# The residual of the last stage as an identity matmul, its gate folded into the weights, its result copied by ScalarE

## The chip, the cores and the metric

The kernel runs on one core of one Trainium2 chip. The metric is the device time of one execution in microseconds. In profile rows PE is TensorE (PEld its weight loads), ACT is ScalarE, DVE is VectorE, POOL is GpSimd and SP is SyncE, which here only issues DMAs.

## The reference

Eight sequences of 128 tokens with 128 channels go through two blocks. Each block adds a gated mixer and a gated feed-forward part to `x`:

```python
x = x + tanh(g_xattn[0]) * birwkv(layernorm(x), ctx, ctx, w, u)          # two scans over the tokens
x = x + tanh(g_ffn[0])   * moe(layernorm(x), ...)                        # 8 experts, top 2, capacity 320
x = x + tanh(g_xattn[1]) * xattn(layernorm(x), ctx, ctx, ...)            # 16 heads of 8 channels, over the heads of a token
x = x + tanh(g_ffn[1])   * lora_ffn(layernorm(x), W1, b1, W2, b2, scale)
```

The change is in the last line. `lora_ffn` is, with `m1` and `m2` products of even and odd tokens of the sequence itself (4 pairs each):

```python
h   = gelu(x @ W1.T + scale * einsum('bsd,bhd->bsh', x, m1) + b1)        # 512 hidden
out = h @ W2.T + scale * einsum('bsh,boh->bso', h, m2) + b2
```

## The kernel before, in words

There is no loop over stages. Each engine has two written lists of steps, `..._HEAD` and `..._TAIL`, and does them in that order; semaphores join the engines. A step is written `name:tile` (or `name:tile:half`, in the head `name:expert`). An engine that waits for one step holds all that stands behind it.

The head holds the scans, the norms, the routing and the expert loop. For expert `e`, PE does `gather:e` (one-hot matmuls), `up:e` (four blocks of three matmuls, L1066 to L1068), `down:e` (L1195) and `back:e` (transposes, L1203). ACT does `high:e` (a cast, L637), `up:e` (four gelus, L644) and `down:e` (L652). The blocks of `up` go round three PSUM banks, `work`, and a block waits until ACT has emptied the bank (`bank_free`). After the last expert POOL fetches rows by indirect DMA (L429), two for each tile.

The tail has one tile per sequence, and the steps of eight tiles are interleaved. The second block's attention: `join` (DVE), `stat3` (moments on ACT), `root3` (a power on POOL, L414), `turn3` and `query` (PE), `eprod` (DVE, L979), `esum` and `eback` (PE), `soft1`, `soft2` (DVE) around `exp` (ACT, L683), `vprod` (DVE, L1013), `vsum` (PE, L1243), `vcopy` (ACT), `wo` (PE), `square` (ACT), `var` (PE, L1256), `stat4` (the variance plus epsilon, read from PSUM, DVE, L1019), `root4` (POOL), `x3` (DVE, L1024). Its residual sum is `x3`.

The last stage proper: `stat5` (ACT), `root5` (POOL), `norm5` (DVE, L1029), `turn5`, `lora`, `up1` (PE), gelu in two halves (ACT, L718), `down1` (PE, L1295, into the PSUM tile `Y5` and 16 columns beside it), `lowT`, `low` (small steps between ACT and PE), `join1` (PE, L1310, adds the rank-4 part and the bias row to `Y5`), and `out` (DVE, L1036): `x = Y5 * gate + x3`, with the gate `tanh(g_ffn[1])` in `tg[:, G_F1]`. SP then stores the tile. `down1` of the next tile waits for `out`, since both use `Y5`. `x3` is written over the buffer `on`.

`down1` reads weights from `down_and_odd(i)`, of which there are two copies with 128 weight columns and 16 columns made for each tile. The bias of the output goes through `low_sb`, in whose row `ONE_ROW` stands a one. A change between exponential and gelu makes ACT load a table.

Of the kernel before, what the change touches and what calls it, by code (L numbers as in the profile page):

```python
# [106 lines left out]
""")
ACT_TAIL = in_order("""
    fbdown:0 fbdown:1 fbdown:2 stat3:0 turn3:0 fbdown:3 stat3:1 turn3:1 ecopy:0 exp:0 stat3:2 turn3:2 ecopy:1 exp:1
    vcopy:0 square:0 ecopy:2 stat5:0 stat3:3 exp:2 turn3:3 vcopy:1 turn5:0 stat3:4 square:1 lora:0 turn3:4 up1:0:0  # L110
    up1:0:1 stat5:1 ecopy:3 lowT:0 vcopy:2 low:0 square:2 exp:3 turn5:1 stat3:5 lora:1 turn3:5 ecopy:4 stat5:2
    stat3:6 up1:1:0 up1:1:1 vcopy:3 exp:4 square:3 lowT:1 turn5:2 stat3:7 lora:2 low:1 ecopy:5 turn3:6 up1:2:0
    stat5:3 up1:2:1 exp:5 vcopy:4 lowT:2 turn3:7 square:4 low:2 turn5:3 lora:3 ecopy:6 up1:3:0 stat5:4 vcopy:5 exp:6
    square:5 up1:3:1 turn5:4 ecopy:7 lowT:3 lora:4 low:3 stat5:5 up1:4:0 exp:7 vcopy:6 up1:4:1 turn5:5 square:6
    lowT:4 lora:5 low:4 up1:5:0 stat5:6 up1:5:1 vcopy:7 turn5:6 square:7 lowT:5 lora:6 low:5 stat5:7 up1:6:0 up1:6:1
    turn5:7 lowT:6 lora:7 low:6 up1:7:0 up1:7:1 lowT:7 low:7
# [1243 lines left out]
```

## Time and profile before

| | us |
|---|---|
| median of 3 runs (lowest, highest) | 205.65 (205.55, 205.84) |
| the profiled execution | 205.03 |
| its span, first to last instruction | 203.2 |
| busy PE / DVE / ACT / POOL in it | 162.1 / 135.7 / 119.8 / 81.1 |
| mean granted TensorE clock | 0.95 of full speed |

The span is what the rows of the profile cover. Busy shares are means over stages that differ: the expert loop ends at about 100 us, the tail takes the rest.

### The profile page before, as it was taken

The page shows a single profiled execution, that of the slowest core. Times are in us where ns is not written, and L with a number is a line of the kernel's source. Part 1 is how long each engine was busy: PE and PEld are TensorE (multiplying, and loading weights), DVE is VectorE, ACT ScalarE, POOL GpSimd, SP SyncE. Part 2 cuts the span into 40 slices and gives each one's busy share as a digit, 9 for nine tenths or more (in the row PEclk, how much of TensorE's full clock was granted, in tenths as well). Part 3 has the DMA queues.
Part 4 walks back from the last instruction along what each step waited for, and adds up shares of the span by engine and source line. Part 5 has one row for each costly group of instructions (what it writes and reads, how often), then busy time and mean ns, then how long its engine had stood idle before and what let it go on. Part 6 is the DMA issues. An engine that isn't in the chain of part 4 may idle for free.

```text
span 203.2 us, 3607 instructions
## 1 busy us (share of the span) xinstructions
PE 162.1 (80%) x1144; PEld 131.6 (65%) x1144; DVE 135.7 (67%) x361; ACT 119.8 (59%) x351; POOL 81.1 (40%) x121
## 2 busy tenths in 40 slices
PE   0291991867999999999894758769888899998993
PEld 0281780333677777776693647559788789898982
DVE  0979657569488665451324699988899899966210
...
PEclk9996698599999999999999696999999999999999
...
DMA packets 9314, 9.98 MB, mean 49 GB/s; under 512 B 1607, under 2 KB 6222, under 8 KB 9296
## 3 DMA queue, kind: packets, MB, share of 16 engines
...
q0 software_dynamic: 512, 1.05, 2.0%
q8 instruction: 9, 0.15, 0.3%
...
## 4 chain that ended last, share of the span: by engine, by line
PE 41%; DVE 19%; ACT 13%; POOL 10%; issue 9%; DMA 5%; SPq 1%; DVEq 0%; ACTq 0%; POOLq 0%
PE ps_mix L1174 7%; PE ps_logit L1195 4%; PE ps_turn L1195 4%; POOL rstd L414 3%; POOL wd L429 3%; PE ps_work L1066 3%; PE ps_work L1067 3%; PE ps_work L1068 3%; DVE fwd L979 3%; PE ps_mix L1225 2%; DMA x<-x_in 2%; PE ps_work L1295 2%; ACT on L553 2%; PE ps_work L1081 2%; DVE bwd L979 2%
## 5 line engine op out<-in xcount | busy, mean ns | idle before, releaser
L429 POOL DMA_INDIRECT wd<-y_rows,index x16 | 19.2, 1197 | 65.4 <-issue 65.4
L414 POOL TENSOR_TENSOR rstd<-ve,minus_half 128x1 f32<-128x1 f32 (+1 forms) x28 | 25.1, 901 | 25.2 <-ACT ve L561 19.8
L1174 PE MATMUL ps_mix<-onehot,xh 128*128 128x320 f16 (+1 forms) x64 | 16.1, 286 | 0.8 <-DVE onehot L886 0.8
L1174 PE MATMUL ps_mix<-onehot,xl 128*128 128x320 f16 (+1 forms) x64 | 15.9, 286 | 0.0
L644 ACT ACTIVATE hid<-ps_work,col 128x320 f32<-128x320 f32 x32 | 14.2, 532 | 0.4 <-PE ps_work L1068 0.4
L886 DVE TENSOR_SCALAR onehot<-iota_s,slot 128x320 f16<-128x320 f16 (+1 forms) x64 | 13.7, 287 | 0.0
L1109 PE MATMUL ps_mix<-ident,fwd 128*128 128x128 f32 x16 | 5.3, 333 | 8.8 <-DVE bwd L783 8.8
L1295 PE MATMUL ps_work<-w1d,ctxT_sb 128*128 128x144 f32 x64 | 10.9, 295 | 1.7 <-ACT ctxT_sb L718 1.7
L1225 PE MATMUL ps_mix<-ident,fwd 128*128 128x128 f32 x64 | 9.5, 301 | 2.2 <-DVE fwd L979 2.2
L1295 PEld LDWEIGHTS ps_work<-w1d,ctxT_sb 128*128 128x128 f32 x64 | 8.8, 191 | 2.7 <-ACT ctxT_sb L718 2.7
L526 POOL TENSOR_TENSOR even<-xn,ident 8x512 f32<-8x512 f32 x8 | 8.3, 1032 | 5.2 <-DVE xn L1029 5.2
L979 DVE TENSOR_TENSOR bwd<-q_sb,kv_sb 128x1024 f32<-128x1024 f32 x8 | 10.2, 1311 | 0.1
L894 DVE CAST xg<-ps_mix 128x320 f16<-128x320 f32 x8 | 3.9, 489 | 9.5 <-PE ps_mix L1174 9.5
L1081 PE MATMUL ps_work<-sw,ctxT_sb 128*128 128x256 f32 x16 | 6.6, 516 | 4.6 <-DMA row<-row_part 4.6
L1066 PE MATMUL ps_work<-xg,wu 128*128 128x320 f16 x32 | 9.6, 299 | 0.8 <-DVE xg L894 0.8
L1243 PE MATMUL ps_work<-ident,src 128*128 128x128 f32 x64 | 9.1, 304 | 1.2 <-DVE on L1024 1.2
L1225 PEld LDWEIGHTS ps_mix<-ident,fwd 128*128 128x128 f32 x64 | 8.4, 160 | 2.3 <-DVE fwd L979 2.3
L1195 PE MATMUL ps_logit<-hid,wd 128*128 128x320 f32 x32 | 9.5, 440 | 0.4 <-issue 0.4
L637 ACT CAST xg<-ps_mix 128x320 f16<-128x320 f32 x8 | 3.4, 425 | 10.8 <-PE ps_mix L1174 10.8
L979 DVE TENSOR_TENSOR fwd<-q_sb,kv_sb 128x1024 f32<-128x1024 f32 x8 | 9.6, 1245 | 0.1
L1013 DVE TENSOR_TENSOR w_stage<-pr,kv_sb 128x1024 f32<-128x1024 f32 x8 | 9.7, 1252 | 0.0
L1068 PE MATMUL ps_work<-xg,wu 128*128 128x320 f16 x32 | 9.6, 299 | 0.0
...
## 6 DMA issues: line engine op xcount, KB each, us to landing
...
even<-xn SPq DMA_DIRECT2D x32, 0.5 KB
...
```

The costliest lines, as they stand in the source:

```text
L414: nc.gpsimd.tensor_tensor(rstd[:, i, a:b], ve[:, i, a:b], minus_half[:, 0:b - a], ALU.pow).then_inc(root_step if shifted else rstd_ok[i], 1)
L429: nc.gpsimd.indirect_dma_start(out=y_got[:, i, t, :], out_offset=None, in_=y_rows[:, :], in_offset=bass.IndirectOffsetOnAxis(ap=index[:, i ...
L644: nc.scalar.activation(hid[:, e % 2, j, :], work_bank("up", e, j)[:, 0:CAP], ACT.Gelu, bias=col[:, C_B1 + e * FB + j:C_B1 + e * FB + j + 1 ...
L886: last = nc.vector.tensor_scalar(onehot[:, e % 2, t, 0:SEEN[t]], iota_s[:, 0:SEEN[t]], slot[:, e, t:t + 1], None, ALU.is_equal)
L979: nc.vector.tensor_tensor(eprod[t % 2].rearrange("p (d h g) -> p d h g", d=DH, h=NH)[:, :, h0:h1, :], qv.broadcast_to(shape), kv, ALU.mult ...
L1066: mm(dst, parts_a[0], parts_b[0], start=True, stop=False)
L1068: return mm(dst, parts_a[1], parts_b[0], start=False, stop=True)
L1081: mm(d, ctxT_sb[:, (g * GT + i) * P:(g * GT + i + 1) * P], sw[:, S_KV:S_KV + 2 * D], start=True, stop=False)
L1174: last = mm(ps_mix[k][:, 0:SEEN[t]], part[:, t, :], onehot[:, e % 2, t, 0:SEEN[t]], start=(n == 0), stop=(n == NB - 1))
L1195: last = mm(ps_down[e % 2][:, 0:CAP], wd[:, e, j, :], hid[:, e % 2, j, :], start=(j == 0), stop=(j == FB - 1))
L1225: last = mm(ps_eT[:, b * P:(b + 1) * P], eprod[t % 2][:, o:o + P], ident[:, :], is_transpose=True, start=(d == 0), stop=(d == DH - 1))
L1295: last = mm(ps_y[:, 0:WD], hid1[:, t % 2, r, :], down_and_odd(t % 2)[:, r, :], start=(r == 0), stop=(r == FB - 1))
```

## The change

- `out` is a copy of `Y5` on ACT. The residual `x3` gets into `Y5` by one more matmul behind `join1`, with the identity as the moving operand.
- The gate is folded in ahead: a new ACT step `gated`, between `down:5` and `up:6` of the head, multiplies both copies of the last weights and the row of ones in `low_sb` by it; `low` multiplies by it as it copies.
- `stat4` moves from DVE to ACT.
- `down1` also waits for `gated`.
- The five tail lists are new orders of the same steps. The number of table loads in ACT's row stays the same.

```diff
@@ ACT_HEAD
-    high:6 down:5 up:6 high:7 down:6 up:7 gap down:7
+    high:6 down:5 gated up:6 high:7 down:6 up:7 gap down:7
@@ PE_TAIL, DVE_TAIL, ACT_TAIL, POOL_TAIL: new orders; of DVE's one line of each
-    query:2 eprod:2 soft2:1 stat4:0 vprod:1 x3:0 join:3 soft1:2 join:4 norm5:0 soft2:2 query:3 eprod:3 stat4:1
+    query:2 join:3 soft2:1 vprod:1 x3:0 eprod:2 query:3 join:4 norm5:0 eprod:3 x3:1 soft1:2 query:4 join:5 soft2:2
...
@@ ACT
-                    nc.scalar.copy(low_sb[0:FB * NL, t % 2, :], LOW[0:FB * NL, :]).then_inc(low_ok, 1)
+                    nc.scalar.activation(low_sb[0:FB * NL, t % 2, :], LOW[0:FB * NL, :], ACT.Copy,
+                                         scale=tg[0:FB * NL, G_F1:G_F1 + 1]).then_inc(low_ok, 1)
+                elif name == "out":
+                    t, = a
+                    act.wait_ge(y_ps, t + 1)
+                    nc.scalar.copy(x[:, t, :], Y5).then_inc(y_ok, 1)
+                elif name == "stat4":
+                    t, = a
+                    act.wait_ge(var_ps, t + 1)
+                    nc.scalar.activation(ve[:, 3, t:t + 1], VAR, ACT.Identity,
+                                         bias=eps_col[:, 0:1]).then_inc(ve_ok[3], 1)
+                elif name == "gated":
+
+                    act.wait_ge(ld_l1, 112)
+                    act.wait_ge(tg_ok, 1)
+                    for i in range(2):
+                        nc.scalar.activation(down_and_odd(i)[:, :, 0:D], down_and_odd(i)[:, :, 0:D], ACT.Copy,
+                                             scale=tg[:, G_F1:G_F1 + 1]).then_inc(gated_ok, 1)
+                    nc.scalar.activation(low_sb[ONE_ROW:ONE_ROW + 1, :, :], low_sb[ONE_ROW:ONE_ROW + 1, :, :], ACT.Copy,
+                                         scale=tg[ONE_ROW:ONE_ROW + 1, G_F1:G_F1 + 1]).then_inc(gated_ok, 1)
@@ DVE
-                elif name == "stat4":
-                    t, = a
-                    dve.wait_ge(var_ps, t + 1)
-                    nc.vector.tensor_scalar(ve[:, 3, t:t + 1], VAR, EPS, None, ALU.add).then_inc(ve_ok[3], 1)
...
-                elif name == "out":
-                    t, = a
-                    dve.wait_ge(y_ps, t + 1)
-                    nc.vector.scalar_tensor_tensor(x[:, t, :], Y5, tg[:, G_F1:G_F1 + 1], x3[:, t, :],
-                                                   ALU.mult, ALU.add).then_inc(y_ok, 1)
@@ PE, down1
                         pe.wait_ge(odd_ok, t + 1)
+                        pe.wait_ge(gated_ok, 3)
@@ PE, join1
-                    nc.tensor.matmul(Y5, low_sb[:, t % 2, :], even2[:, t % 2, :], start=False, stop=True,
+                    nc.tensor.matmul(Y5, low_sb[:, t % 2, :], even2[:, t % 2, :], start=False, stop=False,
+                                     skip_group_check=True)
+                    nc.tensor.matmul(Y5, ident[:, :], x3[:, t, :], start=False, stop=True,
                                      skip_group_check=True).then_inc(y_ps, 1)
```

On ACT, in the expert loop at expert 6, the order before is this (`L637` is `high`, `L652` is `down`, `L644` the four gelus of `up`):

```order
L637 CAST xg<-ps_mix 128x320
L652 ACTIVATE yT_sb<-ps_logit,col 128x320
L644 ACTIVATE hid<-ps_work,col 128x320 x4
L637 CAST xg<-ps_mix 128x320
L652 ACTIVATE yT_sb<-ps_turn,col 128x320
L644 ACTIVATE hid<-ps_work,col 128x320 x4
```

and now, at the same place (`L750` and `L752` are `gated`):

```order
L637 CAST xg<-ps_mix 128x320
L652 ACTIVATE yT_sb<-ps_logit,col 128x320
L750 ACTIVATE w1d<-w1d,tg 128x4x128 x2
L752 ACTIVATE low_sb<-low_sb,tg 1x256
L644 ACTIVATE hid<-ps_work,col 128x320 x4
L637 CAST xg<-ps_mix 128x320
L652 ACTIVATE yT_sb<-ps_turn,col 128x320
L644 ACTIVATE hid<-ps_work,col 128x320 x4
```

Three instructions stand ahead of the gelus of expert 6; all else keeps its place.

On DVE, at the end of the program, before (from the softmax of the last tile on; `L1013` is `vprod:7`, `L1019` `stat4`, `L1024` `x3`, `L1036` `out`, `L1029` `norm5`):

```order
L1000 TENSOR_TENSOR pr<-pr,rs 128x256
L1013 TENSOR_TENSOR w_stage<-pr,kv_sb 128x1024 x2
L1019 TENSOR_SCALAR ve<-ps_work 128x1
L1024 SCALAR_TENSOR_TENSOR on<-ps_work,rstd,xb 128x128
L1036 SCALAR_TENSOR_TENSOR x<-ps_work,tg,on 128x128
L1029 TENSOR_SCALAR xn<-on,neg_mean,rstd 128x32x4
L1019 TENSOR_SCALAR ve<-ps_work 128x1
L1024 SCALAR_TENSOR_TENSOR on<-ps_work,rstd,xb 128x128
L1036 SCALAR_TENSOR_TENSOR x<-ps_work,tg,on 128x128
L1029 TENSOR_SCALAR xn<-on,neg_mean,rstd 128x32x4
L1036 SCALAR_TENSOR_TENSOR x<-ps_work,tg,on 128x128 x2
```

and now (`L1032` is `vprod:7`, `L1039` `x3`, `L1044` `norm5`):

```order
L1019 TENSOR_TENSOR pr<-pr,rs 128x256
L1032 TENSOR_TENSOR w_stage<-pr,kv_sb 128x1024 x2
L1039 SCALAR_TENSOR_TENSOR on<-ps_work,rstd,xb 128x128
L1044 TENSOR_SCALAR xn<-on,neg_mean,rstd 128x32x4
L1039 SCALAR_TENSOR_TENSOR on<-ps_work,rstd,xb 128x128
L1044 TENSOR_SCALAR xn<-on,neg_mean,rstd 128x32x4
```

`x3:6` stands directly behind `vprod:7`, and DVE has nothing left to do once `norm5:7` is done.

On PE, at the last two tiles, now (`L1315` is `low`, `L1290` and `L1294` `up1`, `L1321` and `L1323` `join1`, `L1306` `down1`):

```order
L1315 MATMUL ps_logit<-ident,lowT 128x128
L1290 MATMUL ps_rank<-xT,w1u 128x128
L1294 MATMUL ps_rank<-u_sb,even 128x128
L1290 MATMUL ps_rank<-xT,w1u 128x128
L1294 MATMUL ps_rank<-u_sb,even 128x128
L1321 MATMUL ps_work<-even,low_sb 128x128
L1323 MATMUL ps_work<-on,ident 128x128
L1290 MATMUL ps_logit<-xT,w1u 128x128
L1294 MATMUL ps_logit<-u_sb,even 128x128
```

Before, the same rows stood there without `L1323`.

## Rows read from the trace of the kernel before

**Rows 1.** Page, part 2: granted TensorE clock in 40 slices of the span.
```profile
PEclk9996698599999999999999696999999999999999
```
**Rows 2.** Stretches: us, busy time of PE, PEld, DVE, ACT, POOL, clock, DMA.
```profile
60.00:90.00 30.00, 30.00 (x199) 21.73 (x198) 19.37 (x83) 14.80 (x35) 0.00 (x0) 1.00 0.10 28
...
155.00:189.00 34.00, 31.70 (x270) 30.09 (x269) 28.53 (x52) 26.63 (x74) 15.93 (x21) 1.00 0.04 10
189.00:201.30 12.30, 11.00 (x78) 9.19 (x76) 1.95 (x6) 5.86 (x21) 3.47 (x6) 1.00 0.06 17
```
**Rows 3.** Chain that ended last: start, us, what.
```profile
90.16 1.96 PE ps_mix L1174 x16
...
104.28 1.22 POOL wd L429
```
**Rows 4.** Waits of DVE, 130 to 186 us: total, times, longest.
```profile
DVE on L1024 <- POOL rstd L414: 1.9, 2, 1.5
DVE xn L1029 <- POOL rstd L414: 1.4, 2, 0.9
DVE sm L996 <- ACT pr L683: 1.1, 2, 1.0
```
**Rows 5.** Waits of PE, 130 to 189 us.
```profile
PE ps_work L1243 <- DVE on L1024: 1.7, 3, 1.0
PE ps_work L1295 <- ACT ctxT_sb L718: 1.7, 3, 0.9
...
PE ps_work L1251 <- ACT attT L690: 0.4, 1, 0.4
```
**Rows 6.** Timeline of ACT, expert 6: start, us, instruction, idle before it.
```profile
88.66 1.77 ACT L644 ACTIVATE hid<-ps_work,col 128x320 f32<-128x320 f32 x4
92.16 0.42 ACT L637 CAST xg<-ps_mix 128x320 f16<-128x320 f32 x1 [1.72 <-PE ps_mix L1174]
```
**Rows 7.** Timeline of PE's weight loads, end of the third and start of the fourth block.
```profile
88.99 0.10 PEld L1068 LDWEIGHTS ps_work<-xg,wu 128*128 128x128 f16 x1
89.23 0.10 PEld L1066 LDWEIGHTS ps_work<-xg,wu 128*128 128x128 f16 x1
```
**Rows 8.** Timeline of ACT: four 128x512 passes in a row.
```profile
42.97 2.50 ACT L624 ACTIVATE hid_fb<-ps_work,col 128x512 f32<-128x512 f32 x4
```
**Rows 9.** Timeline of ACT: a table load and the gelus behind it.
```profile
152.92 1.28 ACT L718 ACT_TABLE_LOAD   x1
154.21 0.38 ACT L718 ACTIVATE ctxT_sb<-ps_rank 128x256 f32<-128x256 f32 x1
154.49 0.38 ACT L718 ACTIVATE ctxT_sb<-ps_logit 128x256 f32<-128x256 f32 x1
```
**Rows 10.** Groups by line, from 105 us: busy us, mean ns, idle before.
```profile
L1310 PE MATMUL ps_work<-even,low_sb 128*128 128x128 f32 x16 | 3.2, 282 | 0.3 <-ACT low_sb L734 0.3
...
L690 ACT COPY attT<-ps_work 128x128 f32<-128x128 f32 x8 | 2.1, 260 | 2.2 <-PE ps_work L1243 2.2
```
**Rows 11.** Timeline of PE: `vsum` of the last tile.
```profile
187.10 1.91 PE L1243 MATMUL ps_work<-ident,w_stage 128*128 128x128 f32 x16
```
**Rows 12.** Timeline of DVE: small steps in a queue, and the last tiles.
```profile
129.04 0.15 DVE L1019 TENSOR_SCALAR ve<-ps_work 128x1 f32<-128x1 f32 x1
129.15 2.36 DVE L1013 TENSOR_TENSOR w_stage<-pr,kv_sb 128x1024 f32<-128x1024 f32 x2
131.43 0.34 DVE L1024 SCALAR_TENSOR_TENSOR on<-ps_work,rstd,xb 128x128 f32<-128x128 f32 x1
131.69 0.34 DVE L953 SCALAR_TENSOR_TENSOR x<-wd,wt,x 128x128 f32<-128x128 f32 x1
...
185.40 0.15 DVE L1019 TENSOR_SCALAR ve<-ps_work 128x1 f32<-128x1 f32 x1
186.21 0.35 DVE L1024 SCALAR_TENSOR_TENSOR on<-ps_work,rstd,xb 128x128 f32<-128x128 f32 x1 [0.66 <-POOL rstd L414]
...
200.90 0.35 DVE L1036 SCALAR_TENSOR_TENSOR x<-ps_work,tg,on 128x128 f32<-128x128 f32 x1 [3.30 <-PE ps_work L1310]
```

More of the change, by code:

```diff
@@ L106 @@
-    vprod:7 stat4:6 x3:6 out:4 norm5:6 stat4:7 x3:7 out:5 norm5:7 out:6 out:7
+    query:2 join:3 soft2:1 vprod:1 x3:0 eprod:2 query:3 join:4 norm5:0 eprod:3 x3:1 soft1:2 query:4 join:5 soft2:2
+    vprod:2 norm5:1 soft1:3 eprod:4 soft2:3 vprod:3 x3:2 query:5 soft1:4 join:6 norm5:2 eprod:5 soft2:4 vprod:4 x3:3
+    soft1:5 query:6 join:7 eprod:6 norm5:3 query:7 eprod:7 soft2:5 x3:4 vprod:5 soft1:6 norm5:4 soft2:6 vprod:6 x3:5
+    soft1:7 norm5:5 soft2:7 vprod:7 x3:6 norm5:6 x3:7 norm5:7
 """)
@@ L108 @@
 ACT_TAIL = in_order("""
[L109 to L113, printed above, removed]
@@ L114 @@
-    square:5 up1:3:1 turn5:4 ecopy:7 lowT:3 lora:4 low:3 stat5:5 up1:4:0 exp:7 vcopy:6 up1:4:1 turn5:5 square:6
-    lowT:4 lora:5 low:4 up1:5:0 stat5:6 up1:5:1 vcopy:7 turn5:6 square:7 lowT:5 lora:6 low:5 stat5:7 up1:6:0 up1:6:1
-    turn5:7 lowT:6 lora:7 low:6 up1:7:0 up1:7:1 lowT:7 low:7
+    fbdown:0 fbdown:1 fbdown:2 stat3:0 turn3:0 fbdown:3 stat3:1 turn3:1 ecopy:0 exp:0 stat3:2 ecopy:1 turn3:2 exp:1
+    vcopy:0 stat3:3 square:0 turn3:3 stat4:0 stat5:0 vcopy:1 square:1 stat3:4 turn3:4 stat4:1 turn5:0 ecopy:2 lora:0
@@ new lines @@
+    stat5:1 exp:2 up1:0:0 ecopy:3 up1:0:1 stat3:5 lowT:0 turn3:5 low:0 exp:3 vcopy:2 turn5:1 out:0 square:2 lora:1
+    stat4:2 up1:1:0 ecopy:4 stat5:2 up1:1:1 exp:4 vcopy:3 lowT:1 turn5:2 turn3:6 square:3 low:1 stat3:6 stat4:3
+    lora:2 out:1 ecopy:5 up1:2:0 stat5:3 up1:2:1 stat3:7 vcopy:4 turn3:7 lowT:2 exp:5 square:4 low:2 turn5:3 ecopy:6
+    lora:3 stat4:4 out:2 up1:3:0 stat5:4 up1:3:1 ecopy:7 exp:6 vcopy:5 turn5:4 lowT:3 square:5 lora:4 low:3 stat4:5
+    up1:4:0 out:3 stat5:5 up1:4:1 exp:7 lowT:4 vcopy:6 turn5:5 low:4 square:6 lora:5 out:4 stat4:6 up1:5:0 stat5:6
@@ L117 @@
+    up1:5:1 vcopy:7 square:7 turn5:6 lowT:5 stat4:7 lora:6 low:5 stat5:7 out:5 up1:6:0 up1:6:1 turn5:7 lowT:6 lora:7
+    low:6 up1:7:0 out:6 up1:7:1 lowT:7 low:7 out:7
 """)
 POOL_TAIL = in_order("""
-    fetch:0 fetch:1 root3:0 xb:0 fetch:2 xb:1 root3:1 fetch:3 fetch:4 root3:2 fetch:5 root4:0 fetch:6 xb:2 root5:0
-    root3:3 even:0 odd:0 root3:4 fetch:7 root4:1 xb:3 root5:1 even:1 root4:2 odd:1 root3:5 xb:4 root5:2 root3:6
-    even:2 odd:2 root3:7 root4:3 xb:5 root5:3 even:3 odd:3 root4:4 xb:6 root5:4 even:4 root4:5 odd:4 xb:7 root5:5
@@ L295, in flamingo_kernel @@
             sem(n) for n in ("row_step", "row3_ok", "high_ok", "split_ok", "xn_ok", "xhigh_ok", "xlow_ok"))
[L296 removed]
+        tri_ok, table_ok, gated_ok = sem("tri_ok"), sem("table_ok"), sem("gated_ok")
         fold_ok, prep_ps, prep_ok = sem("fold_ok"), sem("prep_ps"), sem("prep_ok")
```

29 lines of the change are left out of this document (14 added, 15 removed).

## The prediction

> **What bounds the kernel now.** I read the clock line and the table of stretches first. The clock line shows full speed from about 127 us to the end [rows 1], so no clock change hides in what follows. The table of stretches [rows 2] shows two regimes. From 60 to 90 us, in the expert loop, PE is busy for all of the 30.00 us while ACT is busy for 14.80 us. In the last stage, which starts when the first gathered rows land at about 108 us, the engines are uneven at first. From 155 to 189 us three engines are close together: PE 31.70, DVE 28.53, ACT 26.63 of 34 us. After 189 us only PE has much to do, 11.00 of 12.3.
>
> The chain of waits [rows 3] says that the gather of the last expert, at 90.16 us, is on the path that ends last, and that the fetches on POOL, at 104.28 us, are too. So whatever delays PE at 90 us delays the whole last stage. The two lists of waits say what the last stage loses inside: DVE 4.4 us between 130 and 186 us (1.9 + 1.4 + 1.1), mostly for the power on POOL [rows 4]; PE 7.2 us between 130 and 189 us in seven rows, of which the first two, for `x3` and for the gelu of ACT, are 1.7 us each and the last 0.4 us [rows 5].
>
> **Part 1: the `gated` step in the expert loop.** ACT gets three more instructions between `down:5` and `up:6`. The cover that one would name is ACT's idle time: between the end of the four gelus of expert 6 and the next cast at 92.16 us it idles 1.72 us [rows 6]. But the place is ahead of the gelus, not behind them. PE computes four blocks for an expert into three banks, and the fourth block needs the bank that the first gelu has emptied. The weight load for the fourth block comes at 89.23 us, 0.24 us after the one ahead of it [rows 7]. The first gelu starts at 88.66 us, and the four take 1.77 us [rows 6]; one is not shorter than a quarter of that, 0.44 us, so it ends at 89.10 us at the earliest. There is at most 0.13 us of slack.
>
> What the three cost: a scaled ACT pass of 128x512 f32 in a queue is 2.50 / 4 = 0.62 us from the four in a row [rows 8]; two make 1.25. The third is one partition of 256 elements; the queued 128x256 gelu takes 154.49 - 154.21 = 0.28 us [rows 9]. Sum 1.5 us. Behind the waiting matmul in PE's queue stand `back:5` and the gather of expert 7, which is on the chain. The inputs of `gated` are no wait: the tanh and the loads are done far earlier. So the head costs **+1.5 us**. Bounds: 1.2 us (three passes at some 0.4 us, if a copy from SBUF is quicker than the gelu from PSUM) to 1.9 us (1.25, the 0.38 us of the last pass without overlap [rows 9], and a refill of PE of about 0.24 us as at 89.23). Less than that would need PE to have other work, and its queue is in order.
>
> **Part 2: the end, behind the last attention sum.** Each tile gets a matmul with the identity. It is a plain f32 matmul in two passes: `L1310` lists 16 rows for 8 calls [rows 10], and PE's sixteen single passes of the attention sum take 1.91 us, 0.11 to 0.12 us a pass [rows 11], so a pair costs 0.22 us. Three of them (tiles 5, 6, 7) stand behind `vsum:7`, where PE is full: +0.66 us. The output step of the last tile goes from DVE, 0.35 us [rows 12], to an ACT copy, 0.26 us by the 128x128 copy from PSUM in `L690` [rows 10]: -0.1 us. The term is **+0.55 us** (bounds 0.1, if only the last pair shows, to 1.0).
>
> **Part 3: the last stage up to `vsum:7`.** Removed from DVE: four `out` steps and seven `stat4` steps ahead of `vprod:7`. In a queue they cost less than their durations: `stat4` 129.15 - 129.04 = 0.11 us, and `out` as much as `x3`, 131.69 - 131.43 = 0.26 us [rows 12]. That is 4 x 0.26 + 7 x 0.1 = 1.7 us. Added to PE ahead of `vsum:7`: five pairs, 1.1 us. Added to ACT over all tiles, from nothing if all of it goes into its idle time: at most 8 x (0.26 + 0.28) = 4.3 us by the rows of the copy [rows 10] and of the queued gelu [rows 9], and about 2.8 us as an estimate, since queued passes overlap. The scale on `low` and on the folded weights costs nothing there.
>
> The plain gain is visible at the last tile. Before, DVE does `stat4:6` at 185.40 us behind `vprod:7`, waits 0.66 us for POOL's power and does `x3:6` at 186.21, and `vsum:7` starts at 187.10 [rows 11, 12]. Now `stat4:6` is ACT's and its power can be ready before `vprod:7` ends, so `x3:6` follows `vprod:7` at once.
>
> I then laid the new rows of the four engines against the durations above, without the head's delay. In the first tiles the new DVE row does two joins, the second `vprod` and `x3:0` before `eprod:2`; `x3:0` has to wait there for POOL, so about 1 us is lost, and the later tiles earn it back. In this walk `vsum:3` starts half a microsecond later than before, `vsum:4` a microsecond earlier, and `vsum:7` at 185.4 us, 1.7 us earlier than 187.10 [rows 11]. Two DVE waits of 1 to 2 us remain in it, for the exponentials of tiles 6 and 7: ACT does them behind a table load that comes after `ecopy:7` and after the second gelu of tile 4. A walk of this kind leaves out refills and slow POOL steps, so I take **-1.2 us**. Bounds: -6.1 us (the 1.7 removed and all 4.4 us of DVE waits [rows 4]) and +1.8 us (five pairs on PE, 1.1, and 0.7 of the ACT work on the path). Between ends so far apart I stay with the row nearest to the case, the 0.66 us wait and the position of `x3:6`.
>
> **The sum.** 1.5 + 0.55 - 1.2 = +0.85 us. The profiled execution took 205.03 us (span 203.2), so 205.9 us; the median of the three runs is 0.62 us above it, so **206.5 us**.
>
> **A rule weighed.** The ACT table load of 1.28 us starts at 152.92 us and the gelu behind it starts at 154.21, with nothing in between [rows 9]. The Trainium skill ("ScalarE: Activation LUTs", section "What ACT_TABLE_LOAD costs") puts a drain of about 1.38 us on top of the load at every switch. The order shows eleven loads in the last stage before and after. If every load cost that much more, ACT would have no room between 155 and 189 us and its 2.8 us of new work would come on top; the trace disagrees, so this adds only a little to the third rival below.
>
> **The rivals.**
> - *Faster, the last stage pays more than the head costs.* The walk's remaining waits could vanish too: 1.7 us of DVE work and half of its 4.4 us of waits, -3.9 us, so 205.65 + 1.5 + 0.55 - 3.9 = 203.8 us. It decides from the point where `vsum:7`, taken without the head's delay, starts over 2.5 us earlier. For it: DVE is busy 28.53 of 34 us and loses waits on POOL. Against it: PE is busier than DVE there and gets work added.
> - *The head's stall doesn't reach the fetches.* Some slack behind expert 6 takes it up: 205.65 - 0.65 = 205.0 us. Against it: PE's 30.00 of 30 us and the tight weight load.
> - *ACT or PE becomes the bound of the last stage.* `vsum:7` comes 1.1 us later by the added pairs: 205.65 + 1.5 + 1.1 + 0.55 = 208.8 us. For it: ACT has to serve `out` and `stat4` in order with two sets of moments and two table loads a tile, and PE's `down1` of the next tile waits for `out`. Against it: PE waited 7.2 us, and the new work can go into that.
>
> **How the numbers follow.** Forecast 0.50, its own range 205.4 to 207.8 us; faster rival 0.18; second 0.10; third 0.22. Called faster or slower is a change of over 0.2% (0.41 us), what can be told from no change here. Faster: 0.18 + 0.08 = 0.26. Same: 0.02 of the second rival and 0.13 from the lower part of the forecast, 0.15. Slower: 0.59. The range that holds the time 8 times in 10 reaches from 204.2 to 208.8 us.
>
> **What would show it.** Step 1: ACT's gelus of expert 6 start near 90.15 us, the fourth block's weight load near 90.7, the first fetch near 105.8 us instead of 104.28. If the fetch stays within 0.3 us of before, step 1 is wrong. Step 2: from the start of `vsum:7` to the end, the time grows by about half a microsecond. Step 3: `x3:6` directly behind `vprod:7`, `vsum:7` near 187.4 us (187.10 + 1.5 - 1.2); DVE waits for `x3` shorter, waits for the sum of exponentials longer. The prediction is wrong as a whole if the last stage, from the first fetch to the last output, changes by more than 2 us either way.

## The result, and the profile after

| | before | after |
|---|---|---|
| median, us (lowest, highest) | 205.6 (205.03, 205.84), 4 runs | 208.15 (207.98, 208.25), 4 runs |
| profiled execution | 205.03 | 208.25 |
| its span | 203.2 | 206.2 |
| busy PE / DVE / ACT / POOL | 162.1 / 135.7 / 119.8 / 81.1 | 165.9 / 133.0 / 125.9 / 82.7 |
| mean granted TensorE clock | 0.95 | 0.94 |

The change makes the kernel slower: ratio 1.0142, 95% interval 1.0118 to 1.0167, which is 2.9 us; the two medians lie 2.55 us apart. The forecast was 206.5 us with a range of 204.2 to 208.8. The sign and the range hold the result; the point is 1.65 us too low, and 208.15 lies above the forecast's own range of 205.4 to 207.8.

Three start times cut the two spans into the three terms of the sum: the first fetch (first row of `L429`), the attention sum `vsum:7` of the last tile (PE, `L1243` before, `L1253` after), and the end of the last output step. The busy totals show why the share of an engine decides nothing here: DVE does 2.7 us less work, and the kernel takes longer.

The first cut. This is the timeline of ACT for expert 6 after the change, and the weight load of PE that waits for it (start, us, instruction, idle before it):

```profile
88.33 0.53 ACT L652 ACTIVATE yT_sb<-ps_logit,col 128x320 f32<-128x320 f32 x1 [1.73 <-PE ps_logit L1205]
88.76 1.32 ACT L750 ACTIVATE w1d<-w1d,tg 128x512 f32<-128x512 f32 x2
90.10 0.51 ACT L752 ACTIVATE low_sb<-low_sb,tg 1x256 f32<-1x256 f32 x1
90.63 1.78 ACT L644 ACTIVATE hid<-ps_work,col 128x320 f32<-128x320 f32 x4
94.12 0.43 ACT L637 CAST xg<-ps_mix 128x320 f16<-128x320 f32 x1 [1.71 <-PE ps_mix L1184]
...
91.21 0.10 PEld L1076 LDWEIGHTS ps_work<-xg,wu 128*128 128x128 f16 x1 [2.03 <-ACT hid L644]
```

The four gelus start at 90.63 us where they started at 88.66 [rows 6]. The weight load for PE's fourth block, which before came 0.24 us after the one ahead of it [rows 7], now waits 2.03 us for the first gelu. ACT still idles 1.71 us ahead of its next cast: its idle time is where it was, behind the gelus, and covers nothing.

The chain that ended last, after the change (start, us, what), shows the same pass on the path, and then the fetches on POOL that answer to [rows 3]:

```profile
88.76 1.32 ACT w1d L750 x2
90.10 0.51 ACT low_sb L752
90.63 0.54 ACT hid L644
92.13 1.96 PE ps_mix L1184 x16
...
106.26 1.22 POOL wd L429
...
134.85 1.79 POOL wd L429
136.94 0.94 POOL wd L429
137.91 0.59 POOL rstd L414
```

The gather moved from 90.16 to 92.13, the first fetch from 104.28 to 106.26: **+1.98 us**.

The last three rows of that chain are new in kind: a pair of fetches at 134.85, in the middle of the last stage, and the power of POOL behind it. The timelines of POOL and of DVE show who waits for that pair:

```profile
133.41 1.27 POOL L517 TENSOR_TENSOR xb<-x,wo_bo 128x128 f32<-128x128 f32 x1 [0.56 <-DVE on L1039]
134.85 1.79 POOL L429 DMA_INDIRECT wd<-y_rows,index  x1 [0.16 <-issue]
136.94 0.94 POOL L429 DMA_INDIRECT wd<-y_rows,index  x1 [0.30 <-issue]
137.91 0.58 POOL L414 TENSOR_TENSOR rstd<-ve,minus_half 128x1 f32<-128x1 f32 x1
139.00 1.89 POOL L526 TENSOR_TENSOR even<-xn,ident 8x512 f32<-8x512 f32 x1 [0.52 <-DVE xn L1044]
...
136.32 0.35 DVE L975 SCALAR_TENSOR_TENSOR x<-wd,wt,x 128x128 f32<-128x128 f32 x1
138.52 0.40 DVE L1044 TENSOR_SCALAR xn<-on,neg_mean,rstd 128x128 f32<-128x128 f32 x1 [1.85 <-POOL rstd L414]
138.78 3.20 DVE L998 TENSOR_TENSOR bwd<-q_sb,kv_sb 128x1024 f32<-128x1024 f32 x2
```

DVE reaches `norm5:0` at 136.67 us and stands for 1.85 us, because the power `root5:0` is queued on POOL behind the two issues of `fetch:6`. From the first fetch to `vsum:7` it took 189.47 - 106.26 = 83.21 us, before 187.10 - 104.28 = 82.82: **+0.39 us**, where -1.2 was forecast.

The end of the last tiles, `vprod:7` on DVE before the change and then DVE, PE and ACT after it:

```profile
183.12 2.36 DVE L1013 TENSOR_TENSOR w_stage<-pr,kv_sb 128x1024 f32<-128x1024 f32 x2
...
186.26 2.36 DVE L1032 TENSOR_TENSOR w_stage<-pr,kv_sb 128x1024 f32<-128x1024 f32 x2
189.06 0.35 DVE L1039 SCALAR_TENSOR_TENSOR on<-ps_work,rstd,xb 128x128 f32<-128x128 f32 x1 [0.44 <-POOL rstd L414]
...
189.47 1.97 PE L1253 MATMUL ps_work<-ident,w_stage 128*128 128x128 f32 x16 [0.58 <-DVE on L1039]
...
204.00 0.27 ACT L739 COPY x<-ps_work 128x128 f32<-128x128 f32 x1 [0.80 <-PE ps_work L1323]
```

`x3:6` does stand directly behind `vprod:7`, and `vsum:7` starts 3.21 us after `vprod:7`, before 3.98 us after it (183.12 to 187.10 [rows 11]). But `x3:6` doesn't follow at once: it still waits 0.44 us for POOL's power. From `vsum:7` to the end of the last output it is 14.80 us, before 201.25 - 187.10 = 14.15: **+0.65 us**. With 1.98 and 0.39 that makes the 3.0 us of the spans.

### The profile page after: what moved, and what is told of

It is laid out like the page before. It is cut to its first block, busy times and chain, and to the rows that moved or that the text cites. A ratio compares the mean times of both kernels' runs of the same rounds, so it can differ in the third digit from the quotient of the medians.

```text
span 206.2 us, 3650 instructions
## 1 busy us (share of the span) xinstructions
PE 165.9 (80%) x1160; PEld 135.4 (66%) x1160; DVE 133.0 (64%) x345; ACT 125.9 (61%) x370; POOL 82.7 (40%) x121
## 4 chain that ended last, share of the span: by engine, by line
PE 40%; DVE 20%; ACT 13%; issue 9%; POOL 9%; DMA 5%; SPq 1%; DVEq 0%; POOLq 0%; ACTq 0%
PE ps_mix L1184 7%; PE ps_logit L1205 4%; PE ps_turn L1205 4%; POOL rstd L414 4%; PE ps_mix L1235 3%; PE ps_work L1076 3%; PE ps_work L1077 3%; DVE bwd L998 3%; PE ps_work L1078 3%; DVE src L1032 3%; DMA x<-x_in 2%; ACT on L553 2%; PE ps_work L1306 2%; POOL wd L429 2%; DVE fwd L998 2%
## 5 line engine op out<-in xcount | busy, mean ns | idle before, releaser
L429 POOL DMA_INDIRECT wd<-y_rows,index x16 | 17.8, 1114 | 67.7 <-issue 67.7
L644 ACT ACTIVATE hid<-ps_work,col 128x320 f32<-128x320 f32 x32 | 14.2, 532 | 0.4 <-PE ps_work L1078 0.4
L1119 PE MATMUL ps_mix<-ident,fwd 128*128 128x128 f32 x16 | 5.8, 360 | 8.8 <-DVE bwd L802 8.8
L1306 PE MATMUL ps_work<-w1d,ctxT_sb 128*128 128x144 f32 x64 | 10.7, 291 | 1.5 <-ACT ctxT_sb L718 1.4
L1235 PE MATMUL ps_mix<-ident,fwd 128*128 128x128 f32 x64 | 10.1, 311 | 2.2 <-DVE fwd L998 2.2
L998 DVE TENSOR_TENSOR bwd<-q_sb,kv_sb 128x1024 f32<-128x1024 f32 x8 | 11.5, 1480 | 0.1
L1076 PE MATMUL ps_work<-xg,wu 128*128 128x320 f16 x32 | 9.6, 299 | 2.5 <-ACT hid L644 1.7
L526 POOL TENSOR_TENSOR even<-xn,ident 8x512 f32<-8x512 f32 x8 | 10.0, 1248 | 3.3 <-DVE xn L1044 3.3
L1253 PE MATMUL ps_work<-ident,w_stage 128*128 128x128 f32 x64 | 8.8, 296 | 2.7 <-DVE on L1039 2.7
L1306 PEld LDWEIGHTS ps_work<-w1d,ctxT_sb 128*128 128x128 f32 x64 | 8.9, 193 | 2.0 <-ACT ctxT_sb L718 2.0
L637 ACT CAST xg<-ps_mix 128x320 f16<-128x320 f32 x8 | 3.4, 426 | 10.8 <-PE ps_mix L1184 10.8
L1253 PEld LDWEIGHTS ps_work<-ident,w_stage 128*128 128x128 f32 x64 | 7.8, 152 | 3.1 <-DVE on L1039 3.1
L1032 DVE TENSOR_TENSOR w_stage<-pr,kv_sb 128x1024 f32<-128x1024 f32 x8 | 9.7, 1252 | 0.1
```

The costliest lines, as they stand in the source:

```text
L429: nc.gpsimd.indirect_dma_start(out=y_got[:, i, t, :], out_offset=None, in_=y_rows[:, :], in_offset=bass.IndirectOffsetOnAxis(ap=index[:, i ...
L644: nc.scalar.activation(hid[:, e % 2, j, :], work_bank("up", e, j)[:, 0:CAP], ACT.Gelu, bias=col[:, C_B1 + e * FB + j:C_B1 + e * FB + j + 1 ...
L998: nc.vector.tensor_tensor(eprod[t % 2].rearrange("p (d h g) -> p d h g", d=DH, h=NH)[:, :, h0:h1, :], qv.broadcast_to(shape), kv, ALU.mult ...
L1032: nc.vector.tensor_tensor(vprod[t % 2].rearrange("p (g h d) -> p g h d", g=NH, h=NH)[:, g0:g1, :, :], pv, vv.broadcast_to(shape), ALU.mult ...
L1076: mm(dst, parts_a[0], parts_b[0], start=True, stop=False)
L1235: last = mm(ps_eT[:, b * P:(b + 1) * P], eprod[t % 2][:, o:o + P], ident[:, :], is_transpose=True, start=(d == 0), stop=(d == DH - 1))
```

## The experiments

All twelve were timed beside the kernel before, in 10 to 12 runs each (e2 in 4); they came in three groups, each with its own runs of it (204.89, 204.85 and 205.35 us), so the ratios are compared, not the medians. The trace gives sharper cuts than the times. This table has them for every kernel, read from its timelines: POOL's idle time ahead of the first fetch, that fetch, the first pass of the first and of the last `vprod` on DVE, `vsum:7` on PE, and the span. The column "clock" is the mean granted TensorE clock between the first fetch and `vprod:0` (1 is its level of 2.4 GHz, 0.5 that of 1.2 GHz).

| kernel | idle | fetch | clock | vprod:0 | vprod:7 | vsum:7 | span | ratio, 95% |
|---|---|---|---|---|---|---|---|---|
| before | 61.47 | 104.28 | 0.90 | 122.24 | 183.12 | 187.10 | 203.2 | 1 |
| after | 63.73 | 106.26 | 0.82 | 124.92 | 186.26 | 189.47 | 206.2 | 1.0142 [1.0118, 1.0167] |
| e1 | 61.52 | 104.13 | 0.73 | 122.78 | 184.13 | 187.34 | 204.1 | 1.0027 [0.9997, 1.0058] |
| e2 | 63.74 | 104.78 | 0.82 | 123.42 | 184.25 | 188.23 | 204.4 | 1.0111 [1.0065, 1.0156] |
| e3 | 61.73 | 104.49 | 0.72 | 123.08 | 183.93 | 187.91 | 204.1 | 0.9996 [0.9975, 1.0018] |
| e4 | 61.60 | 104.33 | 0.91 | 122.47 | 183.53 | 187.74 | 204.3 | 1.0036 [1.0009, 1.0063] |
| e5 | 61.32 | 103.05 | 0.73 | 121.77 | 181.35 | 184.56 | 201.3 | 0.9947 [0.9922, 0.9972] |
| e6 | 61.60 | 103.74 | 0.91 | 121.84 | 182.92 | 186.13 | 202.9 | 1.0016 [0.9991, 1.0042] |
| e7 | 61.88 | 104.04 | 0.91 | 122.42 | 182.52 | 186.50 | 202.6 | 0.9965 [0.9940, 0.9990] |
| e8 | 61.31 | 103.59 | 0.82 | 122.19 | 181.58 | 185.57 | 201.8 | 0.9952 [0.9919, 0.9984] |
| e9 | 61.71 | 103.92 | 0.91 | 122.24 | 181.87 | 185.07 | 201.8 | 0.9976 [0.9940, 1.0012] |
| e10 | 61.83 | 103.96 | 0.91 | 122.34 | 183.19 | 187.17 | 203.3 | 0.9992 [0.9965, 1.0019] |
| e11 | 63.17 | 104.70 | 0.91 | 123.05 | 182.62 | 185.83 | 202.6 | 1.0044 [1.0013, 1.0075] |
| e12 | 61.44 | 103.22 | 0.82 | 121.86 | 183.56 | 187.55 | 203.8 | 1.0063 [1.0034, 1.0093] |

From `vprod:0` to `vprod:7` the kernels with the same orders and the same work agree within 0.1 us: before, e2, e3, e10: 60.88, 60.83, 60.85, 60.85; after and e1: 61.34, 61.35. From the first fetch to `vprod:0` there is no pattern by order, but there is one by the granted clock: the seven kernels with 0.72 to 0.82 there take 18.59 to 18.72 us, the seven with 0.90 or 0.91 take 17.96 to 18.38. The kernel before, with 0.90 and 17.96, is the quickest; the changed kernel had 0.82 and took 18.66. So within the +0.39 us of the middle term some 0.7 us goes with the clock of that profiled execution and not with the orders; e2 and e3, which keep the old orders, had 0.82 and 0.72 and show 18.64 and 18.59. No run varied the clock alone. The rest is the change's: +0.46 us between the two `vprod`, and -0.77 us from `vprod:7` to `vsum:7`.

### Where gated stands (e1, e2, e3, e10, e11)

**e1** is the changed kernel with `gated` moved:

```diff
-    high:6 down:5 gated up:6 high:7 down:6 up:7 gap down:7
+    high:6 down:5 up:6 high:7 down:6 up:7 gap down:7 gated
```

> The changed kernel with the three gating passes moved on ACT from ahead of expert 6's gelus to behind the last down step of the head, where ACT idled 2.59 us before its next copy. If the stall of expert 6 (gather of expert 7 at 92.13 us instead of 90.16) is worth its full length, this is 1.9 us faster than the changed kernel: 206.2 us, and the first fetch is back at 104.3 us. Rival: the last stage after the first fetch is not a fixed length, and a shift of its start is partly made up there; then less than 1 us comes back, 207.2 us or more.

Measured: ratio 1.0027 against 1.0142, so the place of `gated` costs 1.15%, 2.4 us. The two ratios come from different groups, and their intervals leave about 0.4% either way. The rest of the program is as in the changed kernel: `vprod:0` to `vprod:7` takes 61.35 us in one and 61.34 in the other.

**e2** is the kernel before with the fold alone, `gated` ahead of `up:6` as in the changed kernel; the output stays on DVE with a plain 1.0 in place of the gate:

```diff
-    high:6 down:5 up:6 high:7 down:6 up:7 gap down:7
+    high:6 down:5 gated up:6 high:7 down:6 up:7 gap down:7
...
-                    nc.vector.scalar_tensor_tensor(x[:, t, :], Y5, tg[:, G_F1:G_F1 + 1], x3[:, t, :],
+                    nc.vector.scalar_tensor_tensor(x[:, t, :], Y5, 1.0, x3[:, t, :],
```

> The kernel before with the gate folded into the last weights, the row of ones and the low step, at the changed kernel's place; the output step on DVE adds Y5 and x3 without the gate; old orders, no identity matmul. By the theory that the head's stall is passed on whole: 205.6 + 1.9 = 207.5 us. By the rival that a shifted start is partly made up in the last stage: 206.6 us or less. If the scaled low copy (0.36 us instead of 0.25) is on the path of each tile, a further 0.1 to 0.4 us.

**e3** is e2 with `gated` behind `down:7`, by the same edit as e1.

> As the fold alone, with the three gating passes behind the last down step of the head. If only their place costs: 205.6 us, same as before, or 205.7 to 206.0 with the longer low copy at the last tile. If folding has a cost of its own (the fold's passes delay the copies of the fallback part, or the shift of phases matters): 206.5 us or more.

Measured: e2 1.0111, e3 0.9996. The place costs the same 1.15% (0.5% either way, as e2 has 4 runs) without any of the new orders, and the fold by itself, with the scale on `low`, costs nothing that the times can show.

**e10** is e2 with `gated` directly behind the gelus of expert 6, where ACT's idle time is:

```diff
-    high:6 down:5 gated up:6 high:7 down:6 up:7 gap down:7
+    high:6 down:5 up:6 gated high:7 down:6 up:7 gap down:7
```

> The kernel before with the gate folded into the weights, gated directly behind the gelus of expert 6 instead of ahead of them. Theory (the place costs because the first gelu has to free a PSUM bank for PE's fourth block): ACT idles 1.72 us there and gated takes 1.87, so the next cast is late by 0.15 us and the time is 205.0 to 205.4 us, like the kernel with gated behind down:7 (204.96). Rival (gated costs its 1.9 us wherever it stands among the experts, because ACT's casts or the shared SBUF path hold PE): 206.7 to 207.2 us.

Measured: 205.12 us, ratio 0.9992, as the theory had it. The timeline of ACT in this kernel:

```profile
88.33 1.77 ACT L644 ACTIVATE hid<-ps_work,col 128x320 f32<-128x320 f32 x4
89.97 1.35 ACT L741 ACTIVATE w1d<-w1d,tg 128x512 f32<-128x512 f32 x2
91.35 0.51 ACT L743 ACTIVATE low_sb<-low_sb,tg 1x256 f32<-1x256 f32 x1
91.88 0.43 ACT L637 CAST xg<-ps_mix 128x320 f16<-128x320 f32 x1
```

The same three instructions fill the idle time that was in front of the cast [rows 6]: the cast starts 3.55 us after the gelus, before 92.16 - 88.66 = 3.50. That settles the mechanism. The rival, that the passes cost their 1.9 us wherever they stand among the experts, falls: one place behind the gelus they cost 0.05 us in the trace, one place ahead of them some 2 us.

**e11** is the changed kernel with `gated` in its place and the swap of e5 below.

> The changed kernel with one swap in POOL's order, root5:0 ahead of fetch:6; gated stays in its place ahead of up:6. If the cost of the head (2 to 2.8 us) and the gain of the swap (1.7 us) are independent: 208.15 - 1.7 = 206.4 us, ratio 1.003 to 1.008. Rival (the later fetches hide behind the late head, so that the swap gains little or the head costs less): under 205.4 or over 207.5 us.

Measured: 206.06 us, 1.0044, against 0.9947 for e5, which differs by the place alone: 0.97%, 2.0 us. Head and last stage add up. POOL's idle time ahead of the first fetch says the same without the scatter of the absolute start: 63.17 to 63.74 us in the three kernels with `gated` ahead of `up:6`, 61.31 to 61.88 us in the eleven others. The means of the two groups differ by 1.97 us.

### The identity matmul (e4)

In the code the identity is the matmul's first argument, its weights, and `x3` is the operand that moves; in "The change" it stands the other way round. **e4** is e3 with the identity matmul and a plain copy on DVE, in the old orders:

```diff
+                    nc.tensor.matmul(Y5, ident[:, :], x3[:, t, :], start=False, stop=True,
+                                     skip_group_check=True).then_inc(y_ps, 1)
...
-                    nc.vector.scalar_tensor_tensor(x[:, t, :], Y5, 1.0, x3[:, t, :],
+                    nc.vector.tensor_copy(x[:, t, :], Y5).then_inc(y_ok, 1)
```

> As the fold alone with its passes moved, plus the identity matmul behind each join, with DVE copying Y5 out; old orders, variance step still on DVE. It is the cost of the identity matmul by itself. If PE bounds the last stage: 8 pairs at 0.22 us, +1.8 us, 207.4 us. If only those behind the last attention sum show: +0.65 us, 206.3 us. Rival: it costs nothing but the last pair, +0.2 us, 205.9 us.

Measured: ratio 1.0036 against 0.9996 for e3, +0.8 us with an uncertainty of about the same size. The trace is sharper: from `vsum:7` to the end of the span 16.56 us, against 16.2 in e3, and 16.7 to 16.8 in every kernel with the new orders. From `vprod:7` to `vsum:7` it is 4.21 us against 3.98: one pair of PE in a row, 0.22 us, as computed. From `vprod:0` to `vprod:7` 0.21 us are added (61.06 against 60.85). So of the five pairs ahead of `vsum:7`, 1.1 us of PE's work, 0.44 us shows, and of the three behind it, 0.66 us, only 0.37. The three parts add up to the 0.8 us of the ratios.

### POOL's order (e5, e9, e12)

**e5** is e1 with one swap in POOL's order:

```diff
-    ... root4:0 xb:2 fetch:6
-    root5:0 even:0 root4:1 ...
+    ... root4:0 xb:2 root5:0
+    fetch:6 even:0 root4:1 ...
```

> The changed kernel with the gating passes moved behind the head's last down step, and on POOL the power of tile 0's last norm put ahead of the two fetches of tile 6. DVE waited 1.85 us for that power. If the queue order on POOL is what the last stage loses, the wait goes and the stage up to the last attention sum is 1.0 to 1.8 us shorter: 203.9 us beside 205.4 for the gating moved alone. Rival: the stage is bound later, by PE and the table loads, and the gain is taken back there: under 0.4 us.

Measured: 203.68 us, ratio 0.9947. It is faster than the changed kernel and, by the interval, than the kernel before. POOL and DVE in this kernel, at the place of the wait:

```profile
131.49 1.52 POOL L414 TENSOR_TENSOR rstd<-ve,minus_half 128x1 f32<-128x1 f32 x1
133.19 1.00 POOL L429 DMA_INDIRECT wd<-y_rows,index  x1 [0.18 <-issue]
...
133.17 0.35 DVE L975 SCALAR_TENSOR_TENSOR x<-wd,wt,x 128x128 f32<-128x128 f32 x1
133.44 0.39 DVE L1044 TENSOR_SCALAR xn<-on,neg_mean,rstd 128x128 f32<-128x128 f32 x1
133.69 2.35 DVE L998 TENSOR_TENSOR bwd<-q_sb,kv_sb 128x1024 f32<-128x1024 f32 x2
137.50 0.35 DVE L1039 SCALAR_TENSOR_TENSOR on<-ps_work,rstd,xb 128x128 f32<-128x128 f32 x1 [1.45 <-POOL rstd L414]
```

The wait of 1.85 us ahead of `norm5:0` is gone, and the two passes behind it take 2.35 us instead of 3.20, as `even:0` now starts at 135.76 us, when they are nearly over. So the swap removes 2.7 us in two places, one behind the other. The wait for `x3:1`, 0.44 us in the changed kernel, is 1.45 us here and takes back 1.0. The net is in the table: `vprod:0` to `vprod:7` 59.58 us instead of 61.35, all of it gained before `vprod:2` (18.92 us after `vprod:0`, against 20.68 in the changed kernel). e11 shows 59.57 us: 1.77 us again.

**e9** is e5 with the next power, too, ahead of its fetch:

```diff
-    xb:3 fetch:7 root5:1
+    xb:3 root5:1 fetch:7
```

> The kernel with root5:0 ahead of fetch:6 and gated behind down:7, and in POOL's order root5:1 now also ahead of fetch:7. Theory (any power of POOL that stands behind a fetch makes DVE late by the fetch's two issues, about 2.4 us, less what DVE has to do meanwhile): DVE's wait for the power of norm5:1 goes too, 202.0 to 203.2 us, ratio to the kernel before 0.986 to 0.992. Rival (the first swap took the only wait on the path; tile 7's rows now land later): 203.5 to 204.5 us.

Measured: 204.55 us, ratio 0.9976, no gain; `vprod:0` to `vprod:7` is 59.63 us. The theory as put there, that every power behind a fetch makes DVE late, falls. In e5 the power of tile 1 ended at 142.35 us and DVE came to `norm5:1` at 142.97 without a wait. The fetch in front of a power costs only where DVE arrives before its end.

**e12** is e8 (below: the kernel before with `stat4` on ACT) and in the old POOL order, too, `fetch:6` behind `root5:0`; here it also passes `xb:2`:

```diff
-    ... root4:0 fetch:6 xb:2 root5:0
+    ... root4:0 xb:2 root5:0 fetch:6
```

> The kernel before with stat4 alone on ACT (203.83 us), and in POOL's order xb:2 and root5:0 ahead of fetch:6. Theory (the gains of stat4 on ACT and of the POOL order add up): DVE's 1.6 us wait for the power of tile 0 goes, 202.2 to 203.2 us, ratio 0.986 to 0.992. Rival (both gains are the same slack of DVE ahead of norm5:0 and x3:0): 203.5 to 204.1 us.

Measured: 206.42 us, ratio 1.0063: slower than before, and by 1.1% slower than e8. Both outcomes that were named are missed. The timelines of POOL and DVE say why:

```profile
127.57 0.55 POOL L413 TENSOR_TENSOR rstd<-ve,minus_half 128x1 f32<-128x1 f32 x1 [0.21 <-ACT ve L737]
131.57 0.45 POOL L516 TENSOR_TENSOR xb<-x,wo_bo 128x128 f32<-128x128 f32 x1 [3.45 <-DVE on L1028]
132.77 0.55 POOL L413 TENSOR_TENSOR rstd<-ve,minus_half 128x1 f32<-128x1 f32 x1 [0.74 <-ACT ve L560]
133.49 1.00 POOL L428 DMA_INDIRECT wd<-y_rows,index  x1 [0.17 <-issue]
134.79 0.94 POOL L428 DMA_INDIRECT wd<-y_rows,index  x1 [0.31 <-issue]
135.75 0.58 POOL L413 TENSOR_TENSOR rstd<-ve,minus_half 128x1 f32<-128x1 f32 x1
...
136.43 0.35 DVE L969 SCALAR_TENSOR_TENSOR q_sb<-ps_mix,rstd,wq_bq 128x128 f32<-128x128 f32 x1 [1.08 <-POOL rstd L413]
143.50 0.35 DVE L1028 SCALAR_TENSOR_TENSOR on<-ps_work,rstd,xb 128x128 f32<-128x128 f32 x1 [1.68 <-POOL rstd L413]
```

`xb:2` has to wait 3.45 us for `x3:0` on DVE. In the order of e8 the fetch filled that time; now it stands behind, and behind the fetch stands `root3:3`, for which DVE waits 1.08 us at `query:3`. In the new POOL order `root3:3` is already ahead of all this, which fits the swap's gain of 1.8 us there and its loss here; no run moved `root3:3` alone. This explains the first half of the loss: `vprod:2` starts 17.62 us behind `vprod:0` in e12, 16.47 in e8. Another 1.2 us comes between `vprod:2` and `vprod:3` (11.34 against 10.14), and it is one wait: DVE waits 1.68 us for `x3:1` (last row), in e8 0.47 us (below). The power it waits for stands behind `fetch:7`, whose two issues start at 136.91 us in e8 and at 140.15 in e12.

### even on POOL beside DVE (e6, e7)

In the changed kernel the pass `even:0` of POOL starts at 139.00 us, 0.22 us after the two products of `eprod:3` on DVE, and takes 1.89 us, while the products take 3.20 (rows above). At `eprod:5`, beside `even:2`, it is the same again. POOL and DVE there:

```profile
157.78 1.90 POOL L526 TENSOR_TENSOR even<-xn,ident 8x512 f32<-8x512 f32 x1 [0.51 <-DVE xn L1044]
...
157.56 3.20 DVE L998 TENSOR_TENSOR bwd<-q_sb,kv_sb 128x1024 f32<-128x1024 f32 x2
```

**e6** is e1 without `even` for the tiles from 2 on, **e7** the kernel before without it; both leave that part of the computation out, and PE doesn't wait for it.

```diff
+                    if t >= 2:
+                        continue
...
-                            pe.wait_ge(even1_ok, t + 1)
+                            pe.wait_ge(even1_ok, min(t, 1) + 1)
```

> The same base, with the even step on POOL (8x512 product) left out for tiles 2 to 7, so the up matmuls of those tiles use old factors. Theory of contention: DVE's eprod passes that took 1.5 to 2.1 us beside it fall to 1.21 us, DVE's busy time in the stage falls by about 0.9 us (the first of the three long pairs belongs to tile 0 and stays) and the kernel is about 1 us faster than its base, 204.4 us. Rival: POOL's step and DVE's are long for another reason, the long passes stay, and only POOL's freed 6 us show.

> The kernel before, with the even step left out for tiles 2 to 7. By the theory of contention it gains less than the new orders do, since only one eprod pair (3.09 us at 154 us) lies beside an even step there: 0.3 to 0.7 us faster than before, and that pair falls to 2.36 us. By the rival both gain the same.

DVE's products of `eprod:3`, `eprod:4` and `eprod:5` in e6:

```profile
135.70 3.21 DVE L1000 TENSOR_TENSOR bwd<-q_sb,kv_sb 128x1024 f32<-128x1024 f32 x2
145.87 2.68 DVE L1000 TENSOR_TENSOR fwd<-q_sb,kv_sb 128x1024 f32<-128x1024 f32 x2
154.50 2.35 DVE L1000 TENSOR_TENSOR bwd<-q_sb,kv_sb 128x1024 f32<-128x1024 f32 x2
```

In e6 the third pair, `eprod:5`, now with no `even` beside it, falls from 3.20 to 2.35 us; the first, beside `even:0`, stays. So the two do lengthen each other. But between the `vprod` of tile 0 and tile 7 e6 takes 61.08 us, 0.27 less than e1, and its ratio is within the interval of e1. e7 saves more, 0.78 us (60.10 against 60.88), in the old orders. So the `even` passes from tile 2 on are not why the new orders missed their gain. The collision at tile 0 is another matter: e6 keeps `even:0`, and no run removes that pass alone. Its 0.85 us is part of the 2.7 us that the swap in e5 removes, and it comes with the wait: DVE's late `norm5:0` releases `even:0` on POOL and `eprod:3` on DVE within 0.3 us of each other.

### stat4 on ACT alone (e8)

**e8** is the kernel before with one part of the change: `stat4` leaves DVE's order and goes into ACT's, each behind a step of which I estimated that it ends with the variance ready.

```diff
-    query:2 eprod:2 soft2:1 stat4:0 vprod:1 x3:0 join:3 soft1:2 join:4 norm5:0 soft2:2 query:3 eprod:3 stat4:1
+    query:2 eprod:2 soft2:1 vprod:1 x3:0 join:3 soft1:2 join:4 norm5:0 soft2:2 query:3 eprod:3 vprod:2 x3:1 query:4
...
-    vcopy:0 square:0 ecopy:2 stat5:0 stat3:3 exp:2 turn3:3 vcopy:1 turn5:0 stat3:4 square:1 lora:0 turn3:4 up1:0:0
+    vcopy:0 square:0 stat4:0 ecopy:2 stat5:0 stat3:3 exp:2 turn3:3 vcopy:1 turn5:0 stat3:4 square:1 lora:0 turn3:4
```

> The kernel before with the variance step alone moved from DVE to ACT, at places in ACT's old order near where it ran; no gate folding, no identity matmul, all else as before. Theory: DVE's row behind the last attention product loses a step and the wait for POOL behind it, x3 of tile 6 at 185.5 instead of 186.2 us and the end 0.5 to 0.8 us earlier: 204.3 us beside 204.9. Rival: ACT's row takes the step no earlier than DVE did and the wait stays, or the PE queue ahead of the last attention sum (up1 of tile 5 until 187.1 us) hides all of it: within 0.3 us.

Measured: 203.83 us, ratio 0.9952, so 1.0 us faster than before, and 1.49 us less between the `vprod` of tiles 0 and 7 (59.39 against 60.88). Six steps left DVE's row in this stretch (`stat4:6` stands behind `vprod:7`), at 0.11 us each in the queue [rows 12] 0.7 us. But the gain is not spread as they are: `vprod:3` comes 28.14 us after `vprod:0` before and 26.61 in e8, and from there to `vprod:7` it takes 32.74 and 32.78 us. What is gone is DVE's waits for POOL's powers. These are `norm5:0` and `x3:1` before, and the same `x3:1`, `x3:6` and `vsum:7` in e8:

```profile
134.74 0.40 DVE L1029 TENSOR_SCALAR xn<-on,neg_mean,rstd 128x128 f32<-128x128 f32 x1 [0.46 <-POOL rstd L414]
142.99 0.35 DVE L1024 SCALAR_TENSOR_TENSOR on<-ps_work,rstd,xb 128x128 f32<-128x128 f32 x1 [1.47 <-POOL rstd L414]
...
141.48 0.35 DVE L1028 SCALAR_TENSOR_TENSOR on<-ps_work,rstd,xb 128x128 f32<-128x128 f32 x1 [0.47 <-POOL rstd L413]
184.43 0.35 DVE L1028 SCALAR_TENSOR_TENSOR on<-ps_work,rstd,xb 128x128 f32<-128x128 f32 x1 [0.49 <-POOL rstd L413]
185.57 1.91 PE L1247 MATMUL ps_work<-ident,w_stage 128*128 128x128 f32 x16
```

The wait for `x3:1` falls from 1.47 to 0.47 us, and that of `norm5:0` is gone; 0.25 us comes back as a wait for an exponential. At the last tile `stat4` on ACT gains nothing: `x3:6` comes 2.85 us after `vprod:7` (before 3.09, changed kernel 2.80), yet `vsum:7` comes 3.99 us after it, as before, and without a wait for DVE.

## Why the prediction was right, and where it was wrong

**Step 1, the head: mechanism right, size too small.** The fourth up block waits for the first gelu, as said, and e1, e3 and e10 show it: remove the three instructions from that place and the cost goes. The term was +1.5 us and measured 1.98 in the pair of traces and 2.0 to 2.4 us in the four timed pairs, each of these with 0.8 to 1.0 us of uncertainty. That is at the upper bound of 1.9 or past it. The part that can be named is the durations: 88.76 to 90.63 is 1.87 us, not 1.53. The two wide passes took 1.34 us instead of 1.25, and the pass over one partition, priced at 0.28 us from a queued 128x256 gelu [rows 9], took 0.53 us of ACT's row. The fetch was forecast near 105.8 us and came at 106.26.

**Step 2, the end: the size right, its parts only in part.** +0.55 forecast, +0.65 in the traces. e4 has the matmul pairs in the old orders, and its end is 0.37 us longer than that of e3, not 0.66. The other 0.2 to 0.3 us comes with the rest of the change, and no run takes it apart. The last output takes 0.27 us on ACT and took 0.35 on DVE [rows 12], as computed.

**Step 3, the last stage: this is the step that failed.** -1.2 us was forecast from a hand walk that gave -1.7; +0.39 was measured. Its anchor, the "plain gain" of `x3:6` behind `vprod:7`, was the wrong reading of the rows: before the change `vsum:7` has no wait in front of it [rows 11], so PE's own row held it there and not `x3:6`. e8 shows it: the same early `x3:6` gives nothing there. The 0.77 us between `vprod:7` and `vsum:7` did come, but only with the new orders, in which PE reaches `vsum:7` 0.58 us before `x3:6` is done; that it is near the 0.66 us of the reading is luck. The count is off by one as well, six `stat4` steps stand ahead of `vprod:7` and not seven, at no cost to the sum. The shorter waits for `x3` and the longer ones for the exponentials came too. Waits of DVE after the change, 124 to 190 us (total, times, longest):

```profile
DVE xn L1044 <- POOL rstd L414: 3.2, 3, 1.9
DVE sm L1015 <- ACT pr L683: 1.8, 2, 1.0
DVE on L1039 <- POOL rstd L414: 1.3, 3, 0.4
```

The first row is what the walk left out: 1.9 us in one wait, at `norm5:0`. The walk put durations on the new orders and left out what the new place of `fetch:6` does. Before it stood ahead of `xb:2`; now it stands behind it, and `xb:2` waits for `x3:0` on DVE, so the fetch starts only then. Its two issues take POOL 134.85 to 137.88, 3.0 us, just when `root5:0` is wanted. The prediction's reservation, "refills and slow POOL steps", named the wrong thing: the steps behind the wait weren't slow, they were queued. With that one swap (e11, e5) the time from `vprod:0` to `vprod:7` is 1.3 us shorter than before (59.57 against 60.88), and with the 0.77 us behind `vprod:7` the last stage gives -2.1 us. So a gain of the promised size was there, and the queue of the fourth engine took 1.8 us of it. It was not the walk's gain, though: e8, with the old orders, gets 59.39 us in the same stretch from `stat4` alone, by shorter waits for POOL.

A part of the +0.39 is the start of the stage, in which the kernel before was 0.7 us quicker at a higher granted clock, 0.90 against 0.82. Without that, step 3 would read -0.3 us, still 0.9 short. The prediction left the clock out because it is full from 127 us on; this start lies ahead of that.

**What was luck.** The sign came from step 1, and that was understood: e11, without the failed wait, is still slower than before. That the range holds the result is less sure a merit. Its upper end is the third rival's 208.8 us, and that rival's cause is not the one that the runs show.

**The rivals.** Step 3's term lies nearer to the third rival's (+1.1) than to the forecast's, but for another reason: e5, with all the same work on ACT and PE, is quicker up to `vsum:7` by the 1.8 us, so the bulk was not theirs. PE is nearly full behind 155 us (33.27 of 34 below), and whether it holds the last tiles there stays open. The second rival, a stall that isn't passed on, is refuted by POOL's idle time ahead of the first fetch. The first rival's condition, a last stage 2.5 us quicker, isn't met even with the swap: 83.21 falls to 81.13 us (e11) from 82.82 before.

**The table loads.** The gelus behind a table load still start at its end, and there are eleven loads as before; the last stage had room for the added ACT work: 29.79 of 34 us busy, before 26.63 [rows 2]:

```profile
155.00:189.00 34.00, 33.27 (x281) 31.52 (x280) 29.68 (x50) 29.79 (x87) 18.72 (x22) 1.00 0.04 9
```
